# Graph layer with two layer norms: mean and variance of the last stage moved to the Pool, its later steps one block later

### What does this kernel compute?

```python
def _layernorm(x, axis=-1, eps=1e-05):
    m = jnp.mean(x, axis=axis, keepdims=True)
    v = jnp.var(x, axis=axis, keepdims=True)
    return (x - m) / jnp.sqrt(v + eps)

# x: 50000 x 96 float32; 50000 edges
edge_index = jnp.stack([src, dst])
x = _layernorm(x + gnn(x, edge_index, edge_attr, ...))     # first layer: edge linear, relu, segment sum, two linears
messages = edge_weight[:, None] * x[dst]                   # second layer
x = _layernorm(x + segment_sum(messages, src, 50000))
```

### What was edited?

In the last stage, the Pool computes mean and variance from the halves that `bn_stats` leaves, in place of VectorE's `bn_aggr`, and also forms the shift. It leaves 96 times the variance, so the root takes a scale of 1/96. Reciprocal, shift, normalizing and store are called one step later than before; the root stays one step ahead. VectorE's statistics wait for the Pool's use of the buffer two blocks back.

```diff
+            def moments(i, s):
+                n = 2 * i + s
...
+                pool.wait_ge(n1.stats, n + 1)
+                if had(i, s, 2):
+                    pool.wait_ge(n1.shift, n - 1)
+                    pool.wait_ge(n1.std, n - 1)
+                pool.sem_inc(s_pool_go, 1)
+                nc.gpsimd.tensor_tensor(small(apart), of[:, :, 1], of[:, :, 4], ALU.subtract).then_inc(s_moment, 1)
+                nc.gpsimd.tensor_tensor(small(spread), of[:, :, 2], of[:, :, 5], ALU.add).then_inc(s_moment, 1)
+                nc.gpsimd.tensor_tensor(small(twice), of[:, :, 1], of[:, :, 4], ALU.add).then_inc(s_moment, 1)
+                pool.wait_ge(s_moment, 5 * n + 3)
+                nc.gpsimd.tensor_tensor(small(part), small(apart), small(apart), ALU.mult).then_inc(s_moment, 1)
+                nc.gpsimd.tensor_scalar(small(minus), small(twice), -0.5, None, ALU.mult)
+                pool.wait_ge(s_moment, 5 * n + 4)
+                nc.gpsimd.tensor_tensor(small(apart), small(part), quarter[0:rows, 0:tiles], ALU.mult).then_inc(s_moment, 1)
+                pool.wait_ge(s_moment, 5 * n + 5)
+                nc.gpsimd.tensor_tensor(mv[0:rows, s, 0:tiles], small(apart), small(spread), ALU.add).then_inc(n1.mv, 1)
+
+            def shifts1(i, s):
...
+                pool.wait_ge(n1.rstd, 2 * i + s + 1)
+                pool.wait_ge(n1.mv, 2 * i + s + 1)
+                nc.gpsimd.tensor_tensor(shift[...], minus[...], rstd[...], ALU.mult).then_inc(n1.shift, 1)
...
+                steps(pool, (-1, shifts1), (1, moments))
...
-                steps_of_four(act, (1, lambda i, s, k, q: root(n1, i, s)), (-1, store_out), (0, end))
+                steps_of_four(act, (1, lambda i, s, k, q: root1(i, s)), (-2, store_out), (-1, end))
...
             def statistics1(i, s, k, q):
                 dve.wait_ge(n1.sum_mm, 2 * i + s + 1)
+                if had(i, s, 2):
+                    dve.wait_ge(n1.mv, 2 * i + s - 1)
...
-                steps_of_four(dve, (2, key_marks), (0, lambda i, s, k, q: invert_root(n1, i, s)), (1, statistics1),
-                              (0, lambda i, s, k, q: shifts(n1, i, s)), (1, lambda i, s, k, q: mean_and_variance(n1, i, s)))
+                steps_of_four(dve, (2, key_marks), (1, statistics1), (-1, lambda i, s, k, q: invert_root(n1, i, s)))
```

More of the change, by code:

```diff
@@ L183, in gnn_kernel @@
         shift = sb("shift", [P, 2, G])
+        twice, apart, spread, part, minus = (sb(name, [P, 2, G]) for name in ("twice", "apart", "spread", "part", "minus"))
+        quarter = sb("quarter", [P, G])
         class Area:
@@ L409, in __init__ @@
                 self.sum_mm = sem(f"{tag}_sum_mm")
+        s_moment = sem("s_moment")
         s_sorted = [sem(f"s_sorted{q}") for q in range(4)]
@@ L755, in _ @@
                 gather(e0, x, F.got, 0, s, True)
+            def moments(i, s):
+                tiles, rows = size(i, s)
+                n = 2 * i + s
+                of = stats[0:rows, s, 0:6 * tiles].rearrange("p (g k) -> p g k", k=6)
+                small = lambda a: a[0:rows, s, 0:tiles]
+                pool.wait_ge(n1.stats, n + 1)
[14 more added lines that the diff above has]
+            def shifts1(i, s):
+                tiles, rows = size(i, s)
+                pool.wait_ge(n1.rstd, 2 * i + s + 1)
+                pool.wait_ge(n1.mv, 2 * i + s + 1)
+                nc.gpsimd.tensor_tensor(shift[0:rows, s, 0:tiles], minus[0:rows, s, 0:tiles], rstd[0:rows, s, 0:tiles],
+                                        ALU.mult).then_inc(n1.shift, 1)
             pool.wait_ge(s_span, 1)
@@ L762, in _ @@
                 steps(pool, (0, place))
+                pool.wait_ge(s_eps, 3)
+                steps(pool, (-1, shifts1), (1, moments))
             with pool.Else():
@@ L864, in root, with root1 @@
                                      ACT.Sqrt, bias=lneps[0:rows, 0:1]).then_inc(n.std, 1)
+            def root1(i, s):
+                tiles, rows = size(i, s)
+                act.wait_ge(n1.mv, 2 * i + s + 1)
+                if had(i, s, 2):
+                    act.wait_ge(n1.rstd, 2 * i + s - 1)
+                nc.scalar.activation(std[0:rows, s, 0:tiles], mv[0:rows, s, 0:tiles], ACT.Sqrt, scale=1.0 / D,
+                                     bias=lneps[0:rows, 0:1]).then_inc(n1.std, 1)
             def normalize(n, y, to, i, s):
@@ L910, in store_bases @@
                                   bases16[LO * u:LO * u + HI, :]).then_inc(s_table, 16)
-            act.wait_ge(s_eps, 2)
+            act.wait_ge(s_eps, 3)
             act.wait_ge(s_zero, 1)
@@ L964, in _ @@
             nc.vector.memset(one[:, :], 1.0).then_inc(s_eps, 1)
+            nc.vector.memset(quarter[:, :], float(D // 4)).then_inc(s_eps, 1)
             nc.vector.memset(entry[0:NB + 1, :], 0).then_inc(s_step, 1)
```

### What did one profiled run look like?

The page is one execution under the profiler, slowest core; times in us unless marked ns, Lnnn a source line. Parts: engine busy times, 40 slices in busy tenths (PEclk is TensorE's granted clock), DMA queues, the critical chain, the costliest instruction groups (busy, mean ns, idle before and its releaser), DMA issues.

```text
span 1882.8 us, 40044 instructions
## 1 busy us (share of the span) xinstructions
PE 1375.3 (73%) x8741; PEld 1169.3 (62%) x8742; DVE 1104.2 (59%) x4560; ACT 797.1 (42%) x1918; POOL 780.6 (41%) x797
## 2 busy tenths in 40 slices
PE   3666556665567757668877989888989888858886
PEld 1456556565567657666656867676877777734443
DVE  8445445555455556457655555555566666548887
ACT  1333323333232323233544455444445444427777
POOL 3144444544444454451344555454555456520000
PEclk9866766667666777777876576666677788779999
DMA  1333433444434344342433333333333333149996
GB/s 35 105 97 111 109 104 93 115 101 109 112 94 113 97 116 113 96 111 70 123 95 86 98 98 100 92 95 98 90 99 94 97 100 104 52 134 271 268 271 203
DMA packets 248209, 215.10 MB, mean 114 GB/s; under 512 B 176504, under 2 KB 226483, under 8 KB 248161
## 3 DMA queue, kind: packets, MB, share of 16 engines
q1 hardware_dynamic: 152793, 121.68, 23.9%
q10 hardware_dynamic: 70344, 54.18, 9.1%
q0 software_dynamic: 25024, 38.65, 7.9%
HBM read 121.34 MB, written 73.88 MB: 104 GB/s over the span
## 4 chain that ended last, share of the span: by engine, by line
PE 40%; DVE 18%; issue 15%; another core or an unknown queue 15%; DVEq 7%; ACT 2%; DMA 1%; ACTq 1%; POOL 0%; SPq 0%; POOLq 0%
PE mid L1474 10%; PE tot_ps L1451 7%; PE tot_ps L1548 4%; PE mid L1428 4%; PE wide L1539 3%; DVE stats L1294 3%; PE wide L1451 3%; PE wide L1417 2%; DVE work L1196 2%; PE tot_ps L1513 2%; DVE nodes L1181 2%; PE tot_ps L1516 2%; PE wide L1527 2%; DVE mv L1304 2%
## 5 line engine op out<-in xcount | busy, mean ns | idle before, releaser
L722 POOL DMA_INDIRECT work<-in_x,get_col x391 | 378.5, 968 | 450.3 <-DVE get_col L974 335.9
L749 POOL DMA_INDIRECT sorted_dram<-work,put_col x391 | 395.6, 1012 | 408.4 <-ACT work L823 214.8
L1451 PE MATMUL tot_ps<-work 128*128 128x96 f32 x1154 | 224.4, 350 | 279.9 <-DVE nodes L1181 254.1
L1451 PEld LDWEIGHTS tot_ps<-work 128*128 128x128 f32 x1154 | 202.5, 259 | 289.6 <-DVE nodes L1181 255.2
L1474 PE MATMUL mid<-nodes,work 128*128 x1918 | 325.9, 341 | 61.3 <-issue 46.2
L1474 PEld LDWEIGHTS mid<-nodes,work 128*128 128x128 f32 x1918 | 306.8, 251 | 67.7 <-issue 65.7
L1181 DVE TENSOR_TENSOR nodes<-nodes,tot_ps 128x192 f32 (+2 forms) x235 | 93.1, 396 | 330.5 <-remote 267.7
L834 ACT ACTIVATE work<-count_up,local_col 128x512 f32<-128x512 f32 x78 | 56.3, 722 | 397.8 <-PE tot_ps L1451 335.1
L871 ACT ACTIVATE nodes<-nodes,shift,rstd (+1 forms) x391 | 148.6, 455 | 64.5 <-DVE shift L1319 36.7
L823 ACT ACTIVATE work<-mid,w_col 128x96 f32<-128x96 f32 x391 | 97.9, 340 | 170.4 <-remote 117.8
L1548 PE MATMUL tot_ps<-w,attr_t 97*128 97x96 f32 (+1 forms) x782 | 139.5, 335 | 37.8 <-issue 31.4
(11 more groups left out here) (152 smaller groups left out, 1903.6 us busy)
## 6 DMA issues: line engine op xcount, KB each, us to landing
sorted_dram<-zeros ACTq DMA_DIRECT2D x79, 424.4 KB
work<-sorted_dram SPq DMA_DIRECT2D x78, 424.4 KB, 4.3
work<-rows_dram SPq DMA_DIRECT2D x156, 160.0 KB
work<-in_edge_attr SPq DMA_DIRECT2D x78, 240.0 KB
work<-in_x SPq DMA_DIRECT2D x78, 240.0 KB
nodes<-work SPq DMA_DIRECT2D x78, 240.0 KB
out_h<-work ACTq DMA_DIRECT2D x78, 240.0 KB, 5.0
work<-in_x,get_col POOLq DMA_INDIRECT x391
```

The costliest lines, as they stand in the source:

```text
L722: nc.gpsimd.indirect_dma_start(to[0:rows, s, g * D:(g + 1) * D], None, rows_of, bass.IndirectOffsetOnAxis(ap=get_col[0:rows, s, g:g + 1], ...
L749: nc.gpsimd.indirect_dma_start(sorted_dram, bass.IndirectOffsetOnAxis(ap=put_col[0:rows, s, g:g + 1], axis=0), F.msg1[0:rows, s, g * WORDS ...
L1451: ins = nc.tensor.matmul(win_ps[k][:, j * D:(j + 1) * D], hot[g][0:rows, j * P:(j + 1) * P], F.msg[0:rows, s, g * D:(g + 1) * D], start=Tr ...
```

### What were the times without the change?

| what | value |
|---|---|
| time, median of 3 runs (lowest, highest) | 1896.5 us (1895.53, 1897.67) |
| time of the profiled execution, its span | 1884.51 us, 1882.8 us |
| busy share of the span: PE, DVE, ACT, POOL | 73%, 59%, 42%, 41% |
| 1740 to 1780 us (last stage), busy of 40 us: PE, DVE, ACT, POOL | 32.76, 35.44, 31.75, 0.00 us |
| same stretch: granted TensorE clock, DMA share | 1.00, 0.92 |

### What did the forecast say?

It took a two-step loop through the four PSUM banks as the bound: terms of 7.5 us, 3.75 us a block, so 78 blocks at 1.25 us more cost 98 us, plus some 4 us of drain: 1998 us, range 1960 to 2040.

### Did it help?

| | before | after |
|---|---|---|
| median (lowest, highest), 10 runs each | 1889.86 us (1881.87, 1897.67) | 2085.07 us (2077.99, 2092.84) |
| profiled execution, its span | 1884.51 us, 1882.8 us | 2079.25 us, 2077.5 us |

A forecast was written before the change was run, and what follows sets the result against it.

The forecast's parts named there:

- VectorE bounds the stage before: Last stage before the change: VectorE's five stages of a step add up to 2.48 us of a 2.50 us block.
- The loop through the banks: Four PSUM banks: TensorE starts block n+1 only once n-3 is normalized; two steps after the change, 3.75 us a block.
- The ring's sum: Chain through the four PSUM banks after the change: its terms add to 7.5 us for two steps, 3.75 us a block.
- TensorE's sums: Term of the chain through the banks: TensorE's sums for a block, 32.76/16 = 2.05 us.
- statistics and reciprocal: Term of the chain, on VectorE: statistics 0.88 us and reciprocal, its last 0.13 us past them.
- the Pool's shift and moments: Term of the chain: shift and seven moments with three waits, estimated from VectorE's 0.15 us operations at about 1.7 us.
- hand-overs: Term of the chain through the banks: passing work between engines, estimated at 0.5 us for two steps.
- ScalarE's step: Term of the chain: ScalarE's root, store issue and normalizing take about 2.25 us a step.
- The likeliest time: Whole kernel: 1998 us, range 1960 to 2040 us, with chance 0.91 of slower.
- The other side: If the bank loop does not bind, ScalarE and transfers set 2.30 us a block, near 1881 us; chance of faster 0.06.
- The longer drain: End of the last stage: the later steps lengthen the drain by some 4 us.

### Why was the prediction right in its direction and wrong in its size?

The change made the kernel 195 us slower, 1889.86 to 2085.07 us, and the main cause is a ring of waits that it closes in two steps: for block n+1 TensorE needs the PSUM bank that the normalizing of block n-3 frees, and ScalarE, which now normalizes block n-1 in step n, first takes the root of block n+1, whose variance needs TensorE's new sums, the statistics and the Pool. With the order inside the step alone turned round (normalizing before the root, reciprocal before the statistics; same engines, same steps) the kernel took 1907.23 us, where the kernel before took 1886.29 us on the same chip: 21 of the 195 us are left. With TensorE kept busy and the Pool undisturbed, but the ring left closed, it took 1995.56 us, 113 us over before on its chip: the ring by itself makes 113 of the 195 us, and the lower clock and the slowed Pool operations that come with it the other 82.

Point by point:

- *VectorE bounds the stage before, 2.48 us a block, and gains nothing from being relieved.* Right: its busy time in 40 us fell from 35.44 to 13.82 us and the block went from 2.50 to 5.0 us.
- *The loop through the banks has two steps after the change and three before.* Right for after: a turn of two blocks is read in the trace of the changed kernel, and in that of the later steps alone, with mean, variance and shift left on VectorE, where it takes 6.40 us and the kernel 1950.12 us, 64 us over before. The three steps of before follow from the order of calls; no trace shows that loop as the limit. With the Pool's work at the earlier steps the kernel took 1915.46 us, 29 us over, held by a ring that the prediction did not name: root, reciprocal, and then the Pool's shift ahead of its next variance, 2.78 us a block. Neither half costs nearly 195 us: the later steps close the ring, and the Pool makes it long.
- *The ring's sum, 7.5 us for two steps.* Here it failed: 10.47 us in the trace, and two of its five terms carry the difference, 2.73 of 2.96 us.

| term of the ring, us | forecast | trace after |
|---|---|---|
| TensorE's sums | 2.05 | 3.57 |
| statistics and reciprocal | 1.01 | 1.01 |
| the Pool's shift and moments | 1.7 | 2.91 |
| ScalarE, root to end of normalizing | 2.25 | 2.44 |
| hand-overs | 0.5 | 0.54 |

- *The first mis-sized term* took the sums at 2.05 us from the full stage of before, where the clock was 1.00. In the ring TensorE waits (3.00 us ahead of the sums shown, 4.92 ahead of the next), the granted clock of the stage falls to 0.75, and sums that follow such a wait run at the lower level, 1.2 GHz: identity matmuls of 1.07 us take 1.96. The Trainium skill, "TensorE: Matmul & The Clock Gate", section "Part 1: The HAM clock gate (the "warmup" mystery)", says that a clock gate lets through a share of the clock that is set by how busy TensorE has recently been. The trace agrees: 0.75 with these waits, 1.00 in the stage before, where TensorE waited 1.0 us at most. The prediction named this as an uncertainty but left it out of the sum. With TensorE kept busy by extra matmuls the granted clock was 0.96 to 1.00 and the kernel took 2014.93 us, 132 us over before on its chip, so 63 of the 195 us less; an estimated 12 us of that come from the Pool's product, which is then no longer slowed.
- *The second mis-sized term* took the Pool's eight operations at about VectorE's 0.15 us. Undisturbed they take 0.19 to 0.23 us, which is near; but in the turn shown one shift and one product of the moments ran beside VectorE's comparison of keys and took 0.68 and 0.83 us, 1.11 us more of the 1.21 that the term was short. The Trainium skill, "GPSIMD Engine Reference", section "8. Key points", says that the Pool shares its SBUF interfaces with VectorE and contends with instructions that have two SBUF inputs; the comparison is one. The trace agrees: with the comparison held back until the Pool was done, both operations took 0.20 us, and the kernel 2044.15 us, 37 us less over before on its chip.
- *ScalarE's step, 2.25 us.* A small miss: the rows of before that it is read from already give 2.44 us from the start of the root (1786.94) to the end of normalizing (1787.66 + 1.72), as does the turn of the changed kernel.
- *The likeliest time, 1998 us, and the range to 2040.* With TensorE kept busy and the comparison held back at once the kernel took 1995.56 us. So the forecast was that of a ring at the full clock and with an undisturbed Pool, and the range ended below what the two could add together, 82 us (195 less 113). That the two times are so near is partly luck: the run was 113 us over a before of 1882.99, the forecast added 102 to 1896.5. How clock and Pool act on each other was not separated: with the comparison alone held back the ring was shorter, but the granted clock stayed at 0.62 to 0.79.
- *The other side, 1881 us by ScalarE and the transfers at 2.30 us a block.* Not reached: even with the order turned round a block took 2.66 us. The transfers' engines were busy for 0.93 of that, 2.47 us for the same bytes, so the busy share of 0.92 in the full stage did not measure a limit of 2.30. What set the 2.66 was not followed up. The longer drain, forecast at some 4 us, is 1.0 us in the traces: from the end of the last sums to the end of the last normalizing it is 6.75 us before and 7.76 after.

### What carries over to other kernels?

When a stage is put one step later, draw the ring from the buffer it frees to its own next turn and count the steps: with a fixed number of buffers each added step comes off the loop's slack, and a call in front of it in the same in-order queue may tie it to a newer block. Call it ahead of what needs a newer block; more buffers would add slack too, by the same count, but that was not tried. And sum such a ring with durations of the state that it will itself bring about (a TensorE that waits, two engines side by side), not with those of the full stage before.

### What did the runs show of the hardware that was not expected?

- A Pool operation on 128x5 numbers takes 0.19 to 0.23 us alone and 0.50 to 0.83 us when it begins during a VectorE operation of 112x640 with two SBUF inputs (0.78 to 0.84 us); it ends 0.04 to 0.07 us after that one. In the changed kernel, 1705 to 2040 us, all 65 that began during a comparison took 0.67 to 0.83 us; of the 463 others one, begun 0.03 us ahead of a comparison, took 0.91 us and the rest 0.19 to 0.23, those beside VectorE's statistics, which read PSUM, among them. Which operation is hit depends on timing: the shift and a product in the changed kernel, other ones in the runs with other orders.
- Extra matmuls without a use made a kernel faster by 63 us (195 us over before became 132), most of it, by the estimate above, because TensorE's granted clock in the stage went from 0.75 to between 0.96 and 1.00.
